# Eight LayerNorm outputs of the last two stages written by ScalarE (scale and shift) in place of VectorE (subtract and multiply)

## The edit

VectorE's pass `(s - mean) * rstd` becomes ScalarE's pass `rstd * s + shift`. The shift is `-mean * rstd`, which GpSimd makes with two operations on 128x1 values, behind its own power. In ScalarE's stream the passes of tiles 0 and 1 of WKV stand ahead of the whole Bitnet stage, those of tiles 2 and 3 at the head of step 2, and those of the Bitnet output at the head of steps 4 to 7, ahead of the copies and activations of the same step. One more constant (zero) is set.

```diff
+    def shifted(self, pool, q):
+        one = slice(q, q + 1)
+        pool.wait_ge(self.rstd_ready, q + 1)
+        self.nc.gpsimd.tensor_tensor(self.nmean[:, one], self.mv[:, q, 0:1], self.rstd[:, one], ALU.mult).then_inc(self.mean_scaled, 1)
+        pool.wait_ge(self.mean_scaled, q + 1)
+        self.nc.gpsimd.tensor_tensor(self.shift[:, one], self.zero[:], self.nmean[:, one], ALU.subtract).then_inc(self.shift_ready, 1)
+
+    def apply_act(self, act, q, source):
+        one = slice(q, q + 1)
+
+        act.wait_ge(self.shift_ready, q + 1)
+        act.wait_ge(self.summed, q + 1)
+        self.nc.scalar.activation(self.xn[:, q, :], source, ACT.Identity, scale=self.rstd[:, one], bias=self.shift[:, one]).then_inc(self.ready, 1)
...
@@ class Wkv
         self.act_shares(act, 1)
+        self.act_output(act, 0)
...
         for q in range(NT):
             self.ln.inverse(pool, q)
+            self.ln.shifted(pool, q)
+
+    def act_output(self, act, h):
+        for q in range(TPH * h, TPH * (h + 1)):
+            self.ln.apply_act(act, q, self.ln.s[:, q, :])
...
             self.ln.stats(dve, q, self.ln.s[:, q, :], self.ln.summed, q + 1)
-        for t in range(TPH):
-            q = TPH * h + t
-            self.ln.apply(dve, q, self.ln.s[:, q, :])
-
...
@@ class BitnetFFN
-    def act(self, act):
+    def act(self, act, rwkv):
         nc = self.nc

         def work(quant, wide, hidden, down, norm):
+            if norm:
+                self.ln.apply_act(act, norm[0], self.ln.s[:, norm[0], :])
+            if quant and quant[0] == 2:
+                rwkv.act_output(act, 1)
             if wide:
...
     def pool(self, pool):
         for q in range(NT):
             self.ln.inverse(pool, q)
+            self.ln.shifted(pool, q)
...
-            if norm:
-                self.ln.apply(dve, norm[0], self.ln.s[:, norm[0], :])
             if hidden:
```

More of the change, by code:

```diff
@@ L1299, in inverse, with for_act @@
         self.nc.gpsimd.tensor_tensor(self.rstd[:, one], self.ve[:, one], self.mhalf[:], ALU.pow).then_inc(self.rstd_ready, 1)
+    def shifted(self, pool, q):
[9 more added lines that the diff above has]
+        self.nc.scalar.activation(self.xn[:, q, :], source, ACT.Identity, scale=self.rstd[:, one], bias=self.shift[:, one]).then_inc(self.ready, 1)
+    def for_act(self, ctx, sem, stage, zero):
+        self.nmean, self.shift = [ctx.enter_context(self.nc.sbuf_tensor(f"{stage}_{n}", [P, NT], F32)) for n in ("nmean", "shift")]
+        self.mean_scaled, self.shift_ready, self.zero = sem(f"{stage}_mean_scaled"), sem(f"{stage}_shift_ready"), zero
     def apply(self, dve, q, source):
@@ L1318, in __init__ @@
         self.ident, self.ident_h = hand.ident, sb("ident_h", [P, P], BF16)
-        self.eps_ln, self.eps_gn, self.mhalf, self.one, self.rnd = [sb(n, [P, 1]) for n in "eps_ln eps_gn mhalf one rnd".split()]
+        self.eps_ln, self.eps_gn, self.mhalf, self.one, self.rnd, self.zero = [sb(n, [P, 1]) for n in "eps_ln eps_gn mhalf one rnd zero".split()]
         self.early = hand.early
@@ L1334, in constants @@
         nc = self.nc
-        for t, value in ((self.eps_ln, LN_EPS), (self.eps_gn, 1e-3), (self.mhalf, -0.5), (self.one, 1.0), (self.rnd, ROUND)):
+        for t, value in ((self.eps_ln, LN_EPS), (self.eps_gn, 1e-3), (self.mhalf, -0.5), (self.one, 1.0), (self.rnd, ROUND), (self.zero, 0.0)):
             nc.vector.memset(t[:], value).then_inc(self.const_ready, 1)
@@ L1339, in constants @@
         nc.vector.tensor_copy(self.ident_h[:], self.ident[:]).then_inc(self.ident_ready, 1)
-CONSTANTS = 5
+CONSTANTS = 6
 class Retention:
@@ L1953, in __init__ @@
         self.ln = LayerNorm(nc, sh.ctx, sem, "w", sh.eps_ln, sh.mhalf, sh.s)
+        self.ln.for_act(sh.ctx, sem, "w", sh.zero)
         self.values_in = sem("w_values_in")
@@ L2156, in __init__ @@
         self.ln = LayerNorm(nc, sh.ctx, sem, "b", sh.eps_ln, sh.mhalf, sh.s)
+        self.ln.for_act(sh.ctx, sem, "b", sh.zero)
         (self.raw0_in, self.raw1_in, self.raw2_in, self.ones_set, self.abs_done, self.total, self.scaled, self.cut_ready, self.below_ready) = [sem("b_" + n) for n in (
@@ L2389, in _ @@
                 rwkv.act(act)
-                bit.act(act)
+                bit.act(act, rwkv)
             @block.gpsimd
```

## What the kernel has to compute

```python
def _layernorm(x, axis=-1, eps=1e-05):
    m = jnp.mean(x, axis=axis, keepdims=True)
    v = jnp.var(x, axis=axis, keepdims=True)
    return (x - m) / jnp.sqrt(v + eps)
...
    x = _layernorm(x + _L1_xattn_ref(64, 64, 256, L1_xattn_w, L1_xattn_u, x, ctx_2048), axis=-1)
    x = _layernorm(x + _L1_ffn_ref(x, L1_ffn_w_gate, L1_ffn_w_up, L1_ffn_w_down), axis=-1)
    return x
```

## The kernel as it stood

| what | value |
|---|---|
| median of three runs | 1138.49 us (1138.21 to 1139.72) |
| the profiled execution's own time | 1139.08 us |
| its span (slowest core) | 1137.3 us |
| spans of the eight cores | 1130.2 to 1137.3 us |
| VectorE busy, from 1100 to 1114 us | 12.76 of 14 us |
| VectorE busy, from 1126 to the end | 4.43 of 11.3 us |
| ScalarE busy, from 1126 to the end | 2.26 of 11.3 us |
| granted TensorE clock, from 1126 to the end | 0.50 |

### Its profile

The page is one execution under the profiler, slowest core; times in us unless marked ns, Lnnn a source line. Parts: engine busy times, 40 slices in busy tenths (PEclk is TensorE's granted clock), DMA queues, the critical chain, the costliest instruction groups (busy, mean ns, idle before and its releaser), DMA issues. The chain is left out here.

```text
span 1137.3 us, 17410 instructions; the slowest of 8 cores (1130.2 to 1137.3 us)
## 1 busy us (share of the span) xinstructions
PE 995.4 (88%) x6736; PEld 740.2 (65%) x6736; DVE 929.5 (82%) x987; ACT 672.7 (59%) x1110; POOL 830.3 (73%) x497
## 2 busy tenths in 40 slices
PE   4588989998999999999989998999899986978344
PEld 1256767766776777677768776877687775946212
DVE  3279799988988998899898989998887955647786
ACT  2675587578657855885588559855874511422323
POOL 0377699879987997899799969997999852121611
PEclk9789999999999999999999999999999995978557
DMA  5500141015101500250015012300240026100000
GB/s 138 149 1 1 29 145 42 1 57 169 36 1 39 186 1 1 65 160 1 24 54 149 1 39 82 105 19 3 93 144 11 1 81 203 39 1 1 1 1 19
DMA packets 39874, 65.12 MB, mean 57 GB/s; under 512 B 21616, under 2 KB 28528, under 8 KB 35056
## 3 DMA queue, kind: packets, MB, share of 16 engines
q1 hardware_dynamic: 39792, 64.01, 18.8%
HBM read 60.07 MB, written 3.93 MB: 56 GB/s over the span
## 5 line engine op out<-in xcount | busy, mean ns | idle before, releaser
L1030 POOL TENSOR_TENSOR m_h<-m_h,m_c_b 128x1024 f32<-128x1024 f32 x255 | 597.7, 2366 | 88.5 <-DVE m_h L1132 88.5
L1132 DVE TENSOR_TENSOR_SCAN m_h<-arena,m_bu 128x1024 f32<-128x1024 f32 x256 | 570.9, 2270 | 40.8 <-PE m_bu L498 37.7
L840 ACT ACTIVATE arena<-m_delta,m_a_neg 128x504 f32<-128x504 f32 x512 | 335.0, 710 | 49.7 <-DVE m_h L1132 49.6
L498 PE MATMUL m_bu<-arena,m_duT 64*128 64x256 f32 x2048 | 274.8, 402 | 33.2 <-DVE m_h L1132 32.9
L522 PEld LDWEIGHTS m_y<-m_ident,m_h 128*128 128x128 f32 x2048 | 233.2, 143 | 72.2 <-issue 61.6
L522 PE MATMUL m_y<-m_ident,m_h 128*128 128x128 f32 x2048 | 274.2, 278 | 0.0
L498 PEld LDWEIGHTS m_bu<-arena,m_duT 64*128 64x128 f32 x2048 | 187.7, 191 | 90.4 <-DVE m_h L1132 52.7
L1049 POOL TENSOR_TENSOR arena<-m_ident,m_bT 128x1024 f32<-128x1024 f32 x32 | 61.0, 1906 | 20.2 <-ACT m_bT L909 20.2
L576 PE MATMUL m_bank_q<-m_w_in,m_xg 128*128 128x128 f32 x512 | 63.2, 277 | 2.4 <-DVE m_sz L1181 2.4
L576 PEld LDWEIGHTS m_bank_q<-m_w_in,m_xg 128*128 128x128 f32 x512 | 60.2, 193 | 3.0 <-DVE m_sz L1181 2.7
L662 PE MATMUL m_bank_q<-m_w_out,m_sz 128*128 128x256 f32 x224 | 53.0, 379 | 0.0
(11 more groups left out here) (338 smaller groups left out, 1315.0 us busy)
## 6 DMA issues: line engine op xcount, KB each, us to landing
m_c_b<-c_scr SPq DMA_DIRECT2D x32, 1024.0 KB, 6.8
m_xg<-in_xT SPq DMA_DIRECT2D x32, 128.0 KB, 3.2
m_xtok<-in_x SPq DMA_DIRECT2D x8, 512.0 KB, 6.9
m_cg<-in_cT SPq DMA_DIRECT2D x8, 512.0 KB, 6.0
w_ternary<-m_tern_w SPq DMA_DIRECT2D x8, 256.0 KB, 3.3
t_w<-w_ternary SPq DMA_DIRECT2D x2, 1024.0 KB, 8.1
m_w_in<-in_w_in SPq DMA_DIRECT2D x2, 512.0 KB, 5.8
m_tern_w<-in_w_fc SPq DMA_DIRECT2D x4, 256.0 KB, 3.2
```

The source lines that it names most:

```text
L498: last = nc.tensor.matmul(out, duT[rows, k % 3, tau, :], diag[rows, (4 * j + nq) % DIAG_RING, tau], start=True, stop=True)
L840: nc.scalar.activation(dA[:, block_no % DA_RING, :, n, :, 1:], by_tile(delta[:, k % DELTA_RING, :])[:, :, :, 1:], ACT.Exp, scale=a_neg[:, ...
L1030: nc.gpsimd.tensor_tensor(h[:, s % H_RING], h[:, s % H_RING], c_b[:, nq].rearrange("p n (h b t) -> p h b n t", h=2, t=P)[:, half], ALU.mul ...
L1132: nc.vector.tensor_tensor_scan(h[:, s % H_RING].rearrange("p b n t -> p (b n t)"), dA[:, block_no % DA_RING, half * 2:half * 2 + 2].rearra ...
```

## Measured

Run time stayed within half a per cent, up by 0.17%.

The changed kernel takes 1141.27 us in the median, the kernel before 1139.20 us (14 runs of each on the same chip). Two runs of the changed kernel took 1211 and 1213 us, with a lower clock on the four cores of one die; such runs are left out of every ratio, and of the medians further down. The ratio is 1.0017, with a 95% interval from 1.0010 to 1.0025: 1.9 us slower. The profiled execution took 1141.79 us, its span is 1140.0 us.

What follows compares the result with a forecast made beforehand. VectorE was taken to set the pace in the last 55 us, with ScalarE and TensorE taking turns in its waits. The terms -1.45 + 0.25 + 1.98 + 0.73 gave +1.5 us: 1140.0 us, range 1138.3 to 1141.9 us.

Steps and rivals of the forecast that it cites:

- the two large costs: At the end: 1.98 us for step 6's later hqT copy, 0.73 us for the last norm's shift and slower pass.
- the last hqT copy: Step 6, tile 3: without slack, the copy and the last down product start 1.98 us later, behind tile 2's norm.
- The last norm: Bitnet's end: the last norm takes 0.54 us more for its shift and 0.19 us more for its pass.
- The gain in WKV's second half: VectorE goes from its last aggregate to the hidden product without waiting for rstd or applying two norms: 1.45 us less.
- The 0.25 us for the quantizing pass behind tile 1's norm: WKV's first half: ScalarE's quantizing pass stands behind the norm of tile 1 and comes 0.25 us later.
- The slack of steps 4 and 5: The hqT copies behind the norms there have some 2 us of slack, by estimate.
- The rival with norms that hold up the gate products of steps 2 and 4: Norms ahead of the xqT copies delay these gate products too, by about 1 us each: 1141.8 us.
- The other case, a kernel of 1138.0 us: If the hqT copy in step 6 had slack on the slowest core, the time would be 1138.0 us.

Runs made afterwards that it cites:

- both repairs: Changed kernel with step 6's hqT copy of tile 3 ahead of tile 2's norm and the very last norm on VectorE: 1138.44 us, ratio 1.0005 to the kernel before.

## Review

### Why the prediction was right

The forecast was 1140.0 us, 1.5 us over a kernel before of 1138.5 us; over 14 runs that kernel took 1139.2 us. Measured were 1.9 us more in the first comparison (ratio 1.0017, 1.0010 to 1.0025) and 2.4 us more in a second one (1.0021, 1.0008 to 1.0034). The direction and the two large costs were right; the gain was mis-sized, and two smaller things were missed. That the sum came so near is in part luck: 0.5 us too little gain on one side stands against 0.35 us of an unforeseen wait, and perhaps a late core, on the other.

Times below that are said to be after the reciprocal are counted, core by core, from the first 128x512 reciprocal of WKV, some 60 us ahead of the end, so that cores and kernels can be compared. A usual core is one of the seven or eight that end within 0.3 us of one another in a trace. The Bitnet stage works in steps 0 to 7: the gate products of a tile in one step, its down product two steps later, its norm in the step behind that. hqT is the transposed input of the down product, which ScalarE copies out of PSUM.

**The main cause: the last hqT copy stands behind a norm in ScalarE's stream.** In step 6 ScalarE was idle for 3.26 us ahead of the norm of tile 2, whose shift wasn't ready, and the copy for the last down product stood behind that norm, though the transposes that it reads had ended 1.45 us before the norm began. Forecast was a copy 1.98 us later. With the copy put ahead of that norm, and nothing else changed, it started 1.90 us sooner after the reciprocal (52.4 us in place of 54.3), and the usual cores ended 1.85 us sooner. The timed runs of that kernel don't show the gain (1141.4 us, ratio 1.0014, 1.0002 to 1.0027). Two others do bear on it. With the copy put ahead and the last norm back on VectorE, the median was 1138.4 us, against 1141.2 us for the changed kernel timed together with it, where the traces give 2.6 us. And with Bitnet's norms alone on ScalarE, so with the loss and without WKV's gain, the kernel took 1143.2 us, 3.8 us more than before (ratio 1.0033, 1.0021 to 1.0045).

**The last norm: right.** Forecast were 0.73 us for two GpSimd operations and a slower pass. From the last aggregate's start to the last norm's end the kernel before took 1.53 us and the changed one 2.24 us; with this one norm back on VectorE it was 1.53 us again. ScalarE's pass with scale and shift per token takes 0.60 us, VectorE's took 0.41 us. The Trainium skill (ScalarE: Activation LUTs, What ACT_TABLE_LOAD costs) gives an activation 186 ns plus 0.833 ns per element, and some 93 ns for each of scale and bias that is read per partition; for 256 elements that makes an estimate of 0.59 us. The trace's 0.60 us agrees.

**The gain in WKV's second half: the mechanism right, the sum too small.** VectorE no longer waits for a norm's rstd and applies two norms ahead of its next product; a quantizing pass on ScalarE was to come later. Forecast were 1.45 us gained and 0.25 us lost again, 1.20 us net. VectorE's hidden product did come 1.47 us sooner behind its last aggregate. The 0.25 us for the quantizing pass behind tile 1's norm was the term that was mis-sized: it cost 0.04 us. And TensorE's clock, which the sum had left out, changed the gain on its way. Starting 1.5 us sooner, the gate products of step 3 ran 3.2 us, partly at the lower clock (0.50 from 32.0 to 35.4 us after the reciprocal), where they had run 1.9 us at the full one (1.00 from 32.6 to 42.8 us); the lead shrank to 0.8 us. Those of step 4 then ran at the full clock throughout (1.9 us, against 2.3 to 2.6), and the lead grew to 1.7 us. The gate products of step 3 took 3.2 to 3.6 us on all 48 cores of the six traces with WKV's norms on ScalarE, and 1.9 to 2.6 us on the 16 cores of the two traces without. But among those 16, five took 2.3 to 2.6 us with nothing moved ahead of them, so the start isn't all that decides. With WKV's norms alone on ScalarE, the usual cores ended 1.7 us sooner than before, and the timed kernel was 1.1 us faster by its ratio, with an interval that reaches 1 (0.9990, 0.9980 to 1.0000).

**The slack of steps 4 and 5: right.** Forecast was that the copies of hqT there, which stand behind a norm too, have some 2 us to spare. They started 2.9 and 2.3 us later than with WKV's norms alone on ScalarE (40.3 against 37.4 us after the reciprocal, and 47.2 against 44.8), and yet VectorE began its sums of tiles 1 and 2 at the same time in both kernels (44.0 and 51.2 us). The lead of 1.7 us was whole when step 6 began.

**Missed: 0.35 us behind the last down product.** VectorE began its sum 0.46 us after the product's end, before 0.10 us. No run shows why. Together, -1.7 + 1.9 + 0.35 + 0.7 makes +1.25 us, and the usual cores ended 1.2 us later than before.

**Missed: a late core.** In five of the six traces with WKV's norms on ScalarE, one core of eight met the lower clock through the gate products of step 3 (3.6 us) and for most of those of step 4 (3.2 to 3.4 us in place of 1.9; in one trace through those of step 4 alone, 3.6 us). It ended about 2.5 us behind the usual ones. In the one trace of the kernel before none of eight did, nor in that of the kernel with both repairs. The metric is the slowest core: in the profiled run of the changed kernel it was such a core, which had been 1.64 us ahead of the next slowest at WKV's reciprocal and ended 0.88 us behind it. It may be what the timed 1.9 and 2.4 us have over the usual cores' 1.2 us. But both intervals (1.1 to 2.9 us and 0.9 to 3.9 us) hold 1.2 us as well, and no run separated it: ends counted from the reciprocal are in the traces alone, and six traces of such kernels, and one of before, are few. Three of the 41 runs on which its medians in the later comparisons rest (1139.5 and 1139.3 us) took 1141.1 to 1141.4 us, so that kernel may have late cores as well.

The rival with norms that hold up the gate products of steps 2 and 4, for 1141.8 us (two times 1 us over 1140.0 would be 1142.0), didn't come about. In step 4 VectorE released them, as before. In step 2 the xqT copy did release the gate products, in place of VectorE, but they were through before VectorE needed them, and its next product waited 0.60 us for ScalarE, as it had before (0.59 us). The other case, a kernel of 1138.0 us because the copy in step 6 has slack on the slowest core, didn't come about either: the down product waited for the copy on every core, and ended later by it.

### What to carry to other kernels

Work that is moved to an idle engine must also be placed in that engine's order: put a pass whose input comes late behind the ones whose input is there, or its wait becomes theirs. Move it only where the old engine's time is on the path. WKV's norms gained 1.7 us on ScalarE, because VectorE was the pace there; Bitnet's gained nothing, because VectorE was waiting anyway (with both repairs the usual cores end at 58.3 us, no sooner than the 58.0 us with WKV's norms alone), and lost 1.9 us by their place ahead of a copy and 0.7 us by the longer chain of the last norm. With several cores, look at the ends of all of them, since a mean or a usual core doesn't set the time.

### What the runs showed of the hardware that was not expected

- The same instructions at the same distance from WKV's reciprocal (within 0.1 us) met a different TensorE clock on different cores of one run: 0.65 in the mean of 4 us on core 7 of the changed kernel, and 0.50 on core 6. The Trainium skill (TensorE: Matmul & The Clock Gate, What's actually happening) says that one kernel shows different numbers of matmuls at the lower clock from run to run. The two traces of the changed kernel agree: core 6 took 3.6 us for the gate products of step 3 in one and 3.2 us in the other, and core 4 took 1.9 us for those of step 4 in one and 3.6 us in the other.
- With Bitnet's norms alone on ScalarE, three cores had the full clock from 32.1 to 42.4 us after the reciprocal, and on the other five it fell at about 35.4 us, within the gate products of step 3, though the products began within 0.1 us of one another (34.2 us). The ends differed by 0.7 us.
- The 0.46 us between the last down product and VectorE's sum is there on core 7 of the changed kernel, after 5.37 us of idleness, and with the copy first, after 3.48 us. With Bitnet's norms alone on ScalarE it is 0.10 us, after 5.03 us. So the length of the wait doesn't make it. It goes with the place of the sum in VectorE's stream: it is there in all four kernels in which VectorE has seven passes fewer ahead of the sum than before, and in none of the three with none, three or four fewer. In the traces of those four, one packet of the instruction queue starts 0.6 to 0.9 us after the sum does; in the other three one starts 3.5 to 9 us ahead of it. So the loading of code may have to do with it, but no run separates it, and the cause stays open.
